# More constant products on TensorE in the first half of a two-layer vision tower

## What was changed

`value(0)` puts 14 products of constants in front of its wait in place of 6, in rounds 0 to 3. `turn` of xn3 gets 7 in rounds 1 to 3 (the 10 of the last round stay). `feature(1)` gets 7 where there is no stage a, which is round 3 alone. In the last round (b == NB) the turn of on gets 3, the output projection 5 and the turn of x8b 5; there the wait for the PSUM bank `ptr` is moved ahead of the products.

```diff
-                    awake(ppv[:, z % 2, :], 3 if z else 6)
+                    awake(ppv[:, z % 2, :], 3 if z else 14)
                     pe.wait_ge(s_att, at(b, 2 * z + 2, HP))
...
                 if v:
+                    if not a:
+                        pe.wait_ge(s_att, at(b, 0, HP))
+                        awake(psc[:, 0, 0:T], 7)
                     feature(1)
...
                 if c:
+                    pe.wait_ge(*ptr_left)
+                    if b == NB:
+                        awake(ptr[:, 0:T], 3)
                     pe.wait_ge(s_on, at(p, 2, 2))
-                    pe.wait_ge(*ptr_left)
...
                 if c:
+                    pe.wait_ge(*ptr_left)
+                    if b == NB:
+                        awake(ptr[:, 0:T], 5)
                     pe.wait_ge(s_onT, at(p, 1))
-                    pe.wait_ge(*ptr_left)
                     project(ptr, onT, wout, Cols(0, C)).then_inc(s_op, 1)
...
                 if c:
+                    pe.wait_ge(*ptr_left)
+                    if b == NB:
+                        awake(ptr[:, 0:T], 5)
                     pe.wait_ge(s_x8b, at(p, 1))
-                    pe.wait_ge(*ptr_left)
...
                     pe.wait_ge(s_y16, at(p, 1))
-                    if b == NB:
-                        awake(ptr[:, 0:T], 10)
+                    awake(ptr[:, 0:T], 10 if b == NB else 7)
                     pe.wait_ge(s_xn3, at(p, 1))
                     turn(xn3, ptr[:, :], ident[:, :]).then_inc(s_xT3p, 1)
```

## The computation

```python
h = _L0_tok_ref(x, L0_tok_scharr)                       # gray + two Scharr filters, abs, mean
h = h + _L0_attn_ref(_layernorm(h), ...)                # linear attention on random features, causal
h = h + _L0_ffn_ref(_layernorm(h), ...)                 # fp8 feed-forward
h = h + _L1_attn_ref(_layernorm(h), ...)                # delta rule
h = h + _L1_ffn_ref(_layernorm(h), ...)                 # 8 experts, top 2
# in _L0_attn_ref
qf = _compute_features(q, omega, quad_nodes, quad_weights)   # 64 features of each of 16 heads
kf = _compute_features(k, omega, quad_nodes, quad_weights)
ctx = jnp.einsum('bhtf,bhtfd->bhtd', qc, kv_cum)             # causal sums of kf x v
den = jnp.maximum(jnp.einsum('bhtf,bhtf->bht', qc, k_cum), 1e-06)
out_c = ctx / den[..., None]
```

## Baseline

| what | before |
|---|---|
| time, median of 3 | 607.23 us |
| the profiled execution: its time, span of its slowest core | 605.19 us, 603.4 us |
| spans of the 8 cores, core 0 to 7 | 597.6, 592.4, 602.7, 602.6, 603.4, 600.4, 594.5, 603.0 us |
| granted PE clock of the cores | 0.929, 0.935, 0.914, 0.917, 0.915, 0.923, 0.936, 0.914 |
| PE busy, DVE busy | 531.8 us (88%), 351.4 us (58%) |
| rounds 0 / 1 / 2 on core 4 (60-96, 96-152, 152-211 us) | clock 0.92, 0.97, 0.94 |
| start of round 3, rest of it (211-228, 228-270 us) | clock 0.70, 0.97 |
| the last round and what follows (270-330 us) | clock 0.82 |
| first 8 products of xn3's projection, round 1 / 2 / 3 | 1.99, 3.78, 1.99 us |
| 8 products of the output projection, round 3 / 4 | 1.99, 3.47 us |

### Profiler output for the unedited kernel

The page is one execution under the profiler, slowest core; times in us unless marked ns, Lnnn a source line. Parts: engine busy times, 40 slices in busy tenths (PEclk is TensorE's granted clock), DMA queues, the critical chain, the costliest instruction groups (busy, mean ns, idle before and its releaser), DMA issues. The chain is left out here.

```text
span 603.4 us, 9469 instructions; the slowest of 8 cores (592.4 to 603.4 us)
## 1 busy us (share of the span) xinstructions
PE 531.8 (88%) x3866; PEld 417.2 (69%) x3866; DVE 351.4 (58%) x774; ACT 197.0 (33%) x310; POOL 170.9 (28%) x196
## 2 busy tenths in 40 slices
PE   9999978989987987877869697998975999999997
PEld 7776655757664755655658686786764888888885
DVE  6253576854898267748899888653455423343422
ACT  0025323512622251233484774060113222222221
POOL 0300100308042601504377889940000210201100
PEclk9998899989999769987959799797979889999999
DMA  6502001000000000000064442005400100000000
GB/s 168 154 1 54 1 1 52 3 1 18 2 1 18 1 0 2 18 1 17 36 103 107 76 90 52 0 2 146 135 1 0 36 1 17 19 17 2 7 11 17
DMA packets 43836, 21.02 MB, mean 35 GB/s; under 512 B 30591, under 2 KB 42385, under 8 KB 43793
## 3 DMA queue, kind: packets, MB, share of 16 engines
q1 hardware_dynamic: 43572, 20.36, 13.6%
q10 hardware_dynamic: 221, 0.06, 0.0%
HBM read 15.17 MB, written 5.24 MB: 34 GB/s over the span
## 5 line engine op out<-in xcount | busy, mean ns | idle before, releaser
L2277 PE MATMUL m_pH<-lanes_then_lead_in,head_then_expert_weights 128*128 128x256 f32 x256 | 63.7, 394 | 0.0
L54 POOL TENSOR_TENSOR idle_pool<-idle_pool 1x1 f32<-1x1 f32 x14 | 4.8, 344 | 205.5 <-DVE ln_mv L784 203.9
L2286 PE MATMUL m_pY<-head_then_expert_weights,m_hid 128*128 128x256 f32 x256 | 61.6, 385 | 0.0
L2181 DVE SCALAR_TENSOR_TENSOR m_acc<-m_pY,m_gate,m_acc 128x256 f32<-128x256 f32 x56 | 24.5, 479 | 62.3 <-PE m_pY L2286 62.3
L2277 PEld LDWEIGHTS m_pH<-lanes_then_lead_in,head_then_expert_weights 128*128 128x128 f32 x256 | 49.6, 198 | 8.0 <-issue 1.3
L2222 ACT ACTIVATE m_hid<-m_pH,m_bi 128x256 f32<-128x256 f32 x64 | 26.8, 470 | 83.4 <-PE m_pH L2277 83.4
L2286 PEld LDWEIGHTS m_pY<-head_then_expert_weights,m_hid 128*128 128x128 f32 x256 | 49.3, 193 | 6.9
L818 DVE TENSOR_TENSOR att<-p_ab,causal 128x768 f32<-128x768 f32 x32 | 30.4, 951 | 31.1 <-PE p_ab L1200 31.0
L1597 POOL TENSOR_TENSOR d_qk_causal<-d_qk_causal,causal 128x512 f32<-128x512 f32 x32 | 39.4, 1295 | 0.0
L1200 PE MATMUL p_ab<-feats 64*128 64x256 f32 (+1 forms) x256 | 31.1, 364 | 7.1 <-DVE att L818 7.1
L1200 PEld LDWEIGHTS p_ab<-feats 64*128 64x128 f32 x256 | 23.1, 195 | 18.8 <-DVE att L818 9.4
(11 more groups left out here) (290 smaller groups left out, 1098.4 us busy)
## 6 DMA issues: line engine op xcount, KB each, us to landing
head_then_expert_weights<-in_w_in SPq DMA_DIRECT2D x1, 2048.0 KB, 11.5
head_then_expert_weights<-in_w_dn SPq DMA_DIRECT2D x1, 2048.0 KB, 18.3
xin<-in_x SPq DMA_DIRECT2D x12, 132.0 KB
xin<-in_x SPq DMA_DIRECT2D x24, 65.0 KB
scr_lanes_k<-d_kk_of_chunks SPq DMA_DIRECT2D x3, 512.0 KB, 4.0
scr_h<-h SPq DMA_DIRECT2D x4, 256.0 KB, 2.3
lanes_then_lead_in<-scr_lanes_k SPq DMA_DIRECT2D x8, 128.0 KB, 3.5
d_squares<-scr_lanes_k SPq DMA_DIRECT2D x8, 128.0 KB, 3.7
```

The source lines that it names most:

```text
L2181: last = nc.vector.scalar_tensor_tensor(acc[:, t, :], pY[e % 2][:, t, :], gate[parity][:, t, e:e + 1], (acc if e else h3[parity])[:, t, :] ...
L2277: last = mm(pH[e % 2][:, f, :], wi[:, e, c, f * P:(f + 1) * P], xT[parity][:, c, :], start=(c == 0), stop=(c == CT - 1))
L2286: last = mm(pY[e % 2][:, t, :], hid[:, e % 2, c, t * P:(t + 1) * P], wd[:, e, c, :], start=(c == 0), stop=(c == CT - 1))
```

## On the chip

The edit cost 1.1% of the run time.

The kernel with the change takes 613.04 us (median of 4 runs, 609.39 to 613.94) against 606.95 us of the kernel before on the same occasion: a ratio of 1.0112 (95% interval 1.0073 to 1.0152), about 6 us more.

The account below looks back on a forecast made before the run. In the first half PE and DVE hand work back and forth, so late PE delays the chain while regained clock repays some. Round terms made +2.6 us, taken as +1.8 for fewer falls elsewhere: 609.0 us, between 602.0 and 614.0.

Parts of the forecast that it names:

- Lateness at the first values: PE's products in front of the first values outlast the idle time: late by 2.0, 1.0, 2.8, 1.0 us in rounds 0 to 3.
- Lateness at the turn (transpose) of xn3: Seven products (3.0 us) in front of xn3's turn outlast its idle time: late by 2.6, 0.9, 1.7 us, rounds 1 to 3.
- Round 1 as a whole: Round 1 along the chain: -0.6, then +2.6 less 0.9 of a later wait, +1.1 us in all.
- Round 2 "about 0": Round 2: +2.2, then +0.9 less 3.0 us of clock regained at xn3's turn, scores and projection; about 0.
- Round 3 "about 2.4 us come back": Round 3's start, with slow features of 2.07 us (usually 1.13): -2.4 us after lateness; round sum -2.4 +1.0 +1.7, +0.3.
- The last round "-0.8": Last round: three and five products against waits of 1 to 1.7 us; output projection loses 1.5 to low clock; net -0.8 us.
- Round 0 "+2.0, nothing was slow": Round 0: +2.0 us, because the mask behind the first values waits for PE and no slow clock there could come back.
- The way to the other side, about 602 us: Slow cores stop falling up to 330 us and near the fastest cores' 592 to 595 us plus lateness; faster overall: 0.36.

## Afterwards

### Why the prediction was right that it is not faster, and too low

**The main cause: eight more constant products in front of the first values outlast the wait that they stand in.** The wait was 0.7 to 2.5 us long, the eight take 3.46 us at the full clock, and PE runs them in order, so what stands behind is late in every round. With only these eight taken out of the change, the kernel took 599.8 to 608.3 us, a ratio to before of 0.9958 (0.9898 to 1.0018), where the whole change has 1.0112 (1.0073 to 1.0152). With eight more on top the time was 627.5 us, 14.5 more, near four rounds of 3.46. With only these eight put into the kernel before, it took 610.3, 610.4 and 618.8 us, a ratio of 1.0112 (0.9977 to 1.0247), which points the same way and does not settle it alone. And VectorE's masks waited 35.3 us for scores in the first half on the mean of the cores, 29.5 before.

**Lateness is not all that the eight came with.** On two of the eight cores the clock also fell behind the second values of round 0. These two ended the first half at 302.8 and 305.8 us and the other six at 295.3 to 295.8, where the mean before was 292.6: of the 5.1 us by which the mean grew, 2.2 stand on these two cores. Such falls stood on 12 of 40 cores in the traces with more than six products at the first values, and on none of 24 in those with six. Whether and how the products bring them stays open.

**Lateness at the first values: right.** The forecast was 2.0, 1.0, 2.8 and 1.0 us in rounds 0 to 3, from the idle time before and 0.43 us for a product; the slowest core showed 1.92, 0.92, 2.70 and 0.96.

**Lateness at the turn (transpose) of xn3: right in size.** Forecast 2.6, 0.9 and 1.7 us in rounds 1 to 3, measured 2.43, 0.78 and 1.53. Round 1 as a whole was given +1.1 us and took 0.8 more (56.29 for 55.52 on the mean of the cores).

**Round 2 "about 0": right for a core whose clock had fallen there.** The turn of xn3 and the projection behind it came back to 0.60 and 1.99 us, from 1.08 and 3.78, and paid for the lateness: 57.61 us for 57.81 on the core that was read. The sum took 2.2 us of the 2.8 of lateness and named nothing that takes up the rest; the trace before has a wait of 0.55 us behind the first values, which is gone after. On cores that had lost less in round 2 before it cost 1.3 to 2.1 us, and 0.8 us on the mean of all.

**Round 3 "about 2.4 us come back" at its start: true on three cores, wrong on the slowest.** The late features ran in 1.13 us on every core, from 2.07 on the core that was read. From the start of round 3 to the products of its first values that core took 21.89 us; after, three cores took 19.41, so the 2.4 us did come back there, three took 21.1, and two 22.7. On the slowest of these the clock was low behind the late features still: features of 1.69 us, and products of 5.49 us for 4.67. There 0.8 us were lost, 3.2 us off the forecast; on the mean of the eight cores 0.7 us came back (20.87 for 21.53). The late features were priced as if filling one wait would keep the clock up to the end of the round's start, which held on three cores of eight.

**The last round "-0.8": wrong, and readable in the diff.** The wait put in front of the output projection's five products is for the bank, and that bank is given back by the copy of the turned `on`, the same event that the projection waits for. So the products start after their data have landed (1.58 us idle, then 2.43 us of products). The projection did win 1.58 us (1.89 for 3.47), yet from the turn of `on` to the work behind the projection 6.17 us pass, 5.63 before. To the last projection for beta the last round took 29.4 us on the mean of the cores, 29.1 before: 0.3 us lost where 0.8 were to come back.

**Round 0 "+2.0, nothing was slow": right in the lateness, wrong in the rest.** On cores whose clock stayed up the round took 48.14 us for 45.75, 2.39 more. But the core that was read had a slow stretch ahead of its first values (a granted clock of 0.66 from 51 to 66 us, products of 5.27 us for 2.86), and its round took 50.7 us, as on five other cores. And after the change the clock fell behind the second values on two of eight cores, where the same wait of 1.97 us had cost nothing before; the round took 55 to 57 us there and 48 to 51 on the others. The sum had no term for new falls.

Together the first half was forecast 2.6 us longer; it was 5.1 longer on the mean of the cores (297.7 for 292.6 us). The terms that failed are the last round (0.8 us to come back, 0.3 lost), the start of round 3 (2.4 to come back, 0.7 did on the mean) and the falls in round 0, which had none. From there to the end the cores took 304.6 us on the mean, 307.0 before; as five traces of other arrangements of the first half show 301.6 to 304.8 there too, and no run varied the second half, what sets it stays open. The forecast of 609.0 us had the sign and the lateness, and about a third of the size, 1.8 of 6.1 us. That 613.04 us lie just inside its range, which ended at 614.0, owes more to the width of the range than to the sum.

**The way to the other side, about 602 us, did not come.** It was that the slow cores would stop losing clock. They lost less: the mean granted clock of the cores rose from 0.914-0.936 to 0.939-0.962. But the products took more time than the clock gave back. With each row of products cut to the idle time of its wait the first half was 3.5 us shorter than before (289.1 for 292.6 us) in one trace and 1.5 in another. On the occasion of the first the kernel took 594.7 and 600.3 us beside 602.5 to 607.3 of before; on the other it took 609.8 and 615.4, not told apart from before (1.0102, interval 0.9977 to 1.0227). So it stays open whether this is faster as a whole.

### What to carry to other kernels

Work put in front of a wait is free only as far as the wait reaches: take the idle time from the trace for each place and each round (here 0.4 to 2.5 us), divide by the duration of one product, and round down; what is over is paid in full by all that stands behind on that engine. Before that, ask whether the event that frees the buffer for such work is the one that the real work waits for, because then nothing of it is hidden. And count a higher clock, or a busier engine, as a means: here PE went from 88% to 91% busy at a higher clock and the kernel lost 1.1%.

The Trainium skill (page "Trainium Kernel Development and Optimization", section "Performance Expectations") calls matmul busy time a bad measure of how near a kernel is to its roofline, because matmuls are pipelined. The trace agrees that it misleads, here for a plainer reason: the 18.7 us more of busy time hold 33.5 us more of products that no one reads.

### What the runs showed of the hardware

How regular the clock's falls are differs from place to place, and the length of one wait does not tell it. Behind the first values of round 1, in front of which PE waits 2.47 us with six products there, the scores took 1.42 to 1.65 us for the usual 0.92 on 20 of the 24 cores of three traces (the kernel before, and two of the change without its eight). Where more products filled that wait to 0.32 us or less, they took 0.92 us on all 40 cores of the other five traces. Behind the second values of round 0 the wait is 1.97 us in every trace; the scores were slow on none of those 24 cores and on 12 of those 40. And behind a wait of 2.43 us in round 3 of the kernel before they were slow on one core of eight.

So the list of slow stretches of a single core is one draw in part: some come back in nearly every execution, and others do not. Round 0 took from 48.1 to 56.9 us over the eight cores of one execution, on one and the same program.
